# Attention probabilities of the first 512 queries transposed on VectorE in 32x32 blocks and moved by SBUF-to-SBUF transfers, with two waits of TensorE placed elsewhere

## The edit

For `qt` 0 to 3 TensorE's 16 transposes, and the two copies out of PSUM, are left out. In their place VectorE, after normalising a tile, transposes its 32x32 blocks from `s_p` into a new buffer `s_tb` (16 KB, over the ring's buffers 0 and 1). After the fourth tile 16 transfers on SyncE's queue carry `s_tb` to `s_pt`, each from 32 partitions to 32 partitions, in runs of 128 elements of bf16 (256 bytes), 512 runs a transfer. `px` of the first 512 queries waits for all of them, and so do the loads of chunks 21 and 22 into these two buffers. The first 512 queries stand in another order within `s_pt`, and ScalarE's copies of P·X put them back (`context`). The first tile's scores begin with the key blocks 2 and 3, and the wait for the last two evictions of G 31 moves from before its first matmul to before the 16th. In the feed-forward part the matmul that sums `s_tp` moves from behind unit 0 to behind unit 1, and ScalarE's copy of `norm_transposed(7)` ahead of the copy to `s_t`.

```diff
+    s_tb = sb("s_tb", 64 * 128, BF16, CH)
+    tb_w = s_tb[:, :].rearrange("p (b t s) -> p b t s", t=4, s=32)
+    tb_r = s_tb[:, :].rearrange("p (c g n) -> p c g n", g=4, n=128)
...
         def key_blocks(qt):
-            return (0, 1, 2, 3) if qt < 2 else (2, 3, 0, 1)
+            return (0, 1, 2, 3) if qt == 1 else (2, 3, 0, 1)
...
+                if k in (21, 22):
+                    g.wait_ge(d_pt, 16 * 16)
...
+            s.wait_ge(dv_tb, 4)
+            for a in range(4):
+                for g in range(4):
+                    s.dma_start(pt_v[32 * g:32 * g + 32, :, a * 128:a * 128 + 128], tb_r[32 * a:32 * a + 32, :, g, :]).then_inc(d_pt, 16)
             s.wait_ge(pe_s, 32)
...
                 if qt == 0:
-                    t.wait_ge(ev_t0, 32)
-                    t.wait_ge(ev_t1, 32)
+                    t.wait_ge(ev_t0, 31)
+                    t.wait_ge(ev_t1, 31)
...
                     for c in range(DC):
+                        if qt == 0 and i == 0 and c == DC - 1:
+                            t.wait_ge(ev_t0, 32)
+                            t.wait_ge(ev_t1, 32)
...
-                if qt:
+                if qt > 4:
                     transposes(qt - 1)
...
             def px(G, qb):
                 k = G // 2
                 chunk_ready(k)
-                t.wait_ge(ac_tr, 4 * qb + 4)
-                t.wait_ge(dv_tr, 4 * qb + 4)
+                if qb:
+                    t.wait_ge(ac_tr, 4)
+                    t.wait_ge(dv_tr, 4)
+                else:
+                    t.wait_ge(d_pt, 16 * 16)
...
-                    if u == 0:
+                    if u == 1:
                         t.wait_ge(ac_l1, 5 * hf + 4)
                         mm(b1, s_sm[:, :], s_tp[:, :], True, True).then_inc(pe_l1, 1)
...
-                if qt >= 2:
-                    a.wait_ge(pe_tr, 2 * (qt - 1))
+                if qt >= 6:
+                    a.wait_ge(pe_tr, 2 * (qt - 5))
+                elif qt >= 2:
+                    a.wait_ge(dv_tb, qt - 1)
...
+            def context(G):
+                a.activation(px_v[:, G - 32, 0:512].rearrange("p (t a s) -> p a t s", t=4, a=4),
+                             bank(2 * pair(G)).rearrange("p (a t s) -> p a t s", t=4, a=4), AF.Copy).then_inc(ev_t0, 1)
...
                 if hf == 0:
                     norm_transposed(6)
+                    norm_transposed(7)
                 a.wait_ge(pe_l1, 2 * hf + 2)
                 a.activation(s_t[:, :], bank(b1), AF.Copy).then_inc(ac_l1, 1)
-                if hf == 0:
-                    norm_transposed(7)
...
-                if qt:
+                if qt > 4:
                     transposed(qt - 1)
...
+                if qt < 4:
+                    v.wait_ge(dv_n, qt + 1)
+                    v.transpose(tb_w[:, :, qt, :], s_p[qt % 2][:, :].rearrange("p (b s) -> p b s", s=32)).then_inc(dv_tb, 1)
```

More of the change, by code:

```diff
@@ L195, in build_program @@
         d_bo, d_bd, d_sd = S("d_bo"), S("d_bd"), S("d_sd")
+        d_pt = S("d_pt")
         d_q, d_su = SS("d_q", NQ), SS("d_su", 2)
@@ L212, in build_program @@
         dv_rs, dv_n, dv_tr, dv_h, dv_bn, dv_mv, dv_rstd = (S(n) for n in ("dv_rs", "dv_n", "dv_tr", "dv_h", "dv_bn", "dv_mv", "dv_rstd"))
-        dv_x, dv_q, dv_d, dv_nmr, dv_y = (S(n) for n in ("dv_x", "dv_q", "dv_d", "dv_nmr", "dv_y"))
+        dv_x, dv_tb, dv_q, dv_d, dv_nmr, dv_y = (S(n) for n in ("dv_x", "dv_tb", "dv_q", "dv_d", "dv_nmr", "dv_y"))
         po_b, po_d = S("po_b"), S("po_d")
@@ L292, in prog_sync @@
                 s.dma_start(s_h[t][:, :], xres[t * 128:(t + 1) * 128, :]).then_inc(d_xr[t], 16)
-            s.wait_ge(pe_tr, 16)
+            s.wait_ge(pe_tr, 8)
             s.dma_start(s_bo[:, :], bo[:].partition_broadcast(128)).then_inc(d_bo, 16)
@@ L417, in prog_pe @@
                 for i, kb in enumerate(key_blocks(qt)):
-                    if qt >= 2 and i == 2:
-                        t.wait_ge(ac_tr, qt - 1)
-                        t.wait_ge(dv_tr, qt - 1)
+                    if qt >= 6 and i == 2:
+                        t.wait_ge(ac_tr, qt - 5)
+                        t.wait_ge(dv_tr, qt - 5)
                     for c in range(DC):
+                        if qt == 0 and i == 0 and c == DC - 1:
+                            t.wait_ge(ev_t0, 32)
+                            t.wait_ge(ev_t1, 32)
                         m = mm(4 * (qt % 2) + kb, qk_v[:, c, qt * 128:(qt + 1) * 128],
@@ L440, in prog_pe @@
             px(32, 0)
-            t.wait_ge(ac_tr, 7)
-            t.wait_ge(dv_tr, 7)
+            t.wait_ge(ac_tr, 3)
+            t.wait_ge(dv_tr, 3)
             px(33, 0)
@@ L618, in transposed @@
             def transposed(qt):
-                a.wait_ge(pe_tr, 2 * qt + 1)
+                a.wait_ge(pe_tr, 2 * (qt - 4) + 1)
                 a.activation(pt_v[:, 0:8, qt * 128:(qt + 1) * 128], bank16(4 * (qt % 2)), AF.Copy).then_inc(ac_tr, 1)
@@ L630, in prog_act @@
                              accum_out=s_sum[:, qt:qt + 1]).then_inc(ac_exp, 1)
-                if 0 < qt < 7:
+                if 4 < qt < 7:
                     transposed(qt - 1)
+            def context(G):
+                a.activation(px_v[:, G - 32, 0:512].rearrange("p (t a s) -> p a t s", t=4, a=4),
+                             bank(2 * pair(G)).rearrange("p (a t s) -> p a t s", t=4, a=4), AF.Copy).then_inc(ev_t0, 1)
             for G in range(32, 34):
                 a.wait_ge(pe_t0, G + 1)
-                a.activation(px_v[:, G - 32, 0:512], bank(2 * pair(G)), AF.Copy).then_inc(ev_t0, 1)
+                context(G)
             transposed(7)
@@ L685, in transposed @@
             def transposed(qt):
-                v.wait_ge(pe_tr, 2 * qt + 2)
+                v.wait_ge(pe_tr, 2 * (qt - 4) + 2)
                 v.tensor_copy(pt_v[:, 8:16, qt * 128:(qt + 1) * 128], bank16(4 * (qt % 2) + 1)).then_inc(dv_tr, 1)
```

## What the kernel has to compute

```python
qkv = einsum('bsh,oh->bso', x, w_qkv) + b_qkv          # x: (4, 2048, 2048)
q, k, v = split(qkv, 3, axis=-1)
probs = softmax(einsum('bqh,bkh->bqk', q, k) / sqrt(2048), axis=-1)
out = einsum('bsh,oh->bso', einsum('bqk,bkh->bqh', probs, v), w_out) + b_out
x = layernorm(x + out)
w_up = dequant4bit(w_up_q, w_up_scale).T               # 2048 x 8192, scale per 64
x2 = relu(x @ w_up + b_up + x @ w_up_lora_a @ w_up_lora_b)
w_down = dequant4bit(w_down_q, w_down_scale).T
y2 = x2 @ w_down + b_down + x2 @ w_down_lora_a @ w_down_lora_b
x = layernorm(x + y2)
```

## Baseline

| | |
|---|---|
| median of 3 runs | 1619.94 us (1619.9 to 1697.83) |
| the profiled execution | 1619.57 us; its slowest core's span 1618.0 us |
| spans of the 8 cores | 1614.4 to 1618.0 us, granted clock 0.997 to 0.999 |
| busy share of the span | TensorE 99%, VectorE 50%, ScalarE 13%, GpSimd 8% |
| chain that ended last | TensorE 98%, DMA 1%, all others 0% |
| DMA share, in tenths, slices of 40 us from 283 and from 324 us | 0 and 1 |

### One profiled run, no edit

How to read it: one execution, slowest core, us unless ns; L and a number is a source line. 1 busy time by engine, 2 the same in 40 slices (tenths; PEclk the granted TensorE clock), 3 DMA queues, 4 the chain that set the end, 5 groups by cost and what they waited for, 6 DMA issues and landing times.

```text
span 1618.0 us, 19863 instructions; the slowest of 8 cores (1614.4 to 1618.0 us)
## 1 busy us (share of the span) xinstructions
PE 1594.8 (99%) x7876; PEld 724.0 (45%) x7876; DVE 811.4 (50%) x619; ACT 217.9 (13%) x286; POOL 132.7 (8%) x124
## 2 busy tenths in 40 slices
PE   7999999999999999999999999999999999999997
PEld 3444444444444444544444444444444444444443
DVE  2221012331111124658886657777766666799932
ACT  2000001220001100342321100000141212100001
POOL 7011000000403100003330000000000000000000
PEclk9999999999999999999999999999999999999999
DMA  9969931016465522012334222232254332323301
GB/s 142 161 109 162 166 70 24 1 41 152 74 128 127 105 52 59 27 48 83 104 93 119 84 70 74 66 86 77 88 153 141 91 95 85 91 92 111 99 33 78
DMA packets 63995, 148.03 MB, mean 91 GB/s; under 512 B 7968, under 2 KB 18336, under 8 KB 57760
## 3 DMA queue, kind: packets, MB, share of 16 engines
q0 software_dynamic: 14080, 51.26, 19.5%
q1 hardware_dynamic: 48672, 89.20, 18.3%
q10 hardware_dynamic: 1152, 6.29, 1.1%
HBM read 189.59 MB, written 8.39 MB: 122 GB/s over the span
## 4 chain that ended last, share of the span: by engine, by line
PE 98%; DMA 1%; DVE 0%; issue 0%; ACT 0%; POOL 0%; DVEq 0%; ACTq 0%; POOLq 0%
PE ps L330 96%; DMA s_ch<-wq 1%; PE ps L404 0%; PE ps L542 0%; PE ps L464 0%; PE ps L526 0%; PE ps L536 0%; PE ps L394 0%; POOL s_xq L247 0%; POOL s_ch L248 0%; ACT s_tp L653 0%; DVE s_bn L715 0%; ACT s_h L599 0%; PE ps L505 0%; ACT s_xt L589 0%
## 5 line engine op out<-in xcount | busy, mean ns | idle before, releaser
L330 PE MATMUL ps<-s_xt,s_w 128*128 128x512 bf16 x2048 | 447.3, 380 | 0.0
L703 DVE SCALAR_TENSOR_TENSOR s_w<-s_q,s_su 128x2048 bf16<-128x2048 int8 x128 | 318.1, 2499 | 125.5 <-PE ps L330 120.4
L330 PEld LDWEIGHTS ps<-s_xt,s_w 128*128 128x128 bf16 x2048 | 199.3, 98 | 245.9 <-issue 10.0
L709 DVE SCALAR_TENSOR_TENSOR s_w<-s_q,s_sd 128x2048 bf16<-128x2048 int8 x112 | 254.2, 2288 | 76.4 <-PE ps L330 76.4
L330 PE MATMUL ps<-s_w,s_x2a 128*128 128x512 bf16 x896 | 194.9, 379 | 0.0
L330 PE MATMUL ps<-s_w,s_x2b 128*128 128x512 bf16 x896 | 194.5, 379 | 0.0
L330 PEld LDWEIGHTS ps<-s_w,s_x2b 128*128 128x128 bf16 x896 | 87.7, 98 | 105.7
L330 PEld LDWEIGHTS ps<-s_w,s_x2a 128*128 128x128 bf16 x896 | 87.1, 98 | 106.1 <-issue 2.0
L330 PE MATMUL ps<-s_xq,s_ch 128*128 128x512 bf16 x512 | 113.4, 383 | 11.9 <-DMA s_ch<-wq 10.4
L330 PE MATMUL ps<-s_qt,s_ch 128*128 128x512 bf16 x512 | 111.9, 379 | 0.0
L330 PE MATMUL ps<-s_ch,s_ctx 128*128 128x512 bf16 x512 | 111.5, 379 | 0.0
(11 more groups left out here) (94 smaller groups left out, 830.9 us busy)
## 6 DMA issues: line engine op xcount, KB each, us to landing
s_q<-upq SPq DMA_DIRECT2D x128, 256.0 KB, 2.7
s_q<-dnq SPq DMA_DIRECT2D x128, 256.0 KB, 2.6
s_ch<-wk POOLq DMA_DIRECT2D x8, 1024.0 KB, 31.6
s_ch<-xn POOLq DMA_DIRECT2D x8, 1024.0 KB, 9.7
s_h<-xres SPq DMA_DIRECT2D x8, 1024.0 KB, 14.9
s_ch<-wv POOLq DMA_DIRECT2D x8, 1024.0 KB, 9.6
s_ch<-wo POOLq DMA_DIRECT2D x8, 1024.0 KB, 10.0
s_su<-ups SPq DMA_DIRECT2D x64, 128.0 KB, 2.1
```

The source lines that it names most:

```text
L330: return t.matmul(bank(b), w, x, start=first, stop=last)
L703: v.scalar_tensor_tensor(wu_v[n % NW], qu_v[p % NQ], 7.5, s_su[k % 2][:, (i % 2) * 128:(i % 2) * 128 + 128].unsqueeze(1).to_broadcast([128 ...
L709: v.scalar_tensor_tensor(ld_v[n - LAST] if n >= LAST else wd_v[n % NW], qd_v[p % NQ], 7.5, s_sd[:, db * 512:(db + 1) * 512].unsqueeze(1).t ...
```

## Forecast, written ahead of the run

TensorE, busy 99% of the span and 98% of the chain, was taken to bound the kernel; 3.6, 1.0 and about 2.1 us leave its stream, sum 6.7 us, giving 1613.5 us, range 1611 to 1621.

## Measured

The kernel needs nearly the same time, 0.45% less.

| | before | after |
|---|---|---|
| median | 1619.95 us (8 runs) | 1612.57 us (8 runs) |
| ratio of the times | | 0.9955, 95% interval 0.9944 to 0.9966 |
| the profiled execution | 1619.57 us | 1613.1 us |
| its slowest core's span | 1618.0 us | 1611.5 us |

What follows compares the result with a forecast made beforehand.

Steps and rivals of the forecast that it cites:

- 64 transposes of four tiles: TensorE's stream: 16 transposes a tile hold it 0.89 us; leaving them out for four tiles saves 3.6 us.
- wait ahead of the first score: TensorE before the first score: the idle 0.94 us goes, 1.0 us with the pipeline's refill.
- wait ahead of the low-rank sum: TensorE in the feed-forward part: the idle 2.10 us goes as unit 1 runs meanwhile, about 2.1 us.
- TensorE's losses count one for one: Whole kernel: whatever leaves TensorE's stream shortens the time, if no new wait replaces it; sum 6.7 us.
- the copies and block transposes nothing: ScalarE and VectorE: copies saved lie off the chain, VectorE idles most of each 14.7 us tile; both count nothing.
- the transfers fit: Between the fourth tile's normalising and P·X: 8192 packets of 256 bytes fit in 36 us, or miss by little.
- The start: Transfers: fourth tile normalised at 316.8 us before, near 313 after; block transpose 2 to 3 us; transfers start near 316.
- The price: Transfers: the queue's mean packet took 97 ns at 1.8 KB; 256-byte packets should cost less, up to 70 ns fits.
- The way to a slower kernel: Transfers at 97 ns a packet take 50 us, end near 366; P·X waits 14 us; 1627 us, under 2% slower.

## Looking back

### Why the prediction was right

The main cause of the 7.4 us (1619.95 to 1612.57 us): TensorE, which is 99% busy and nearly the whole chain that ended last, lost three pieces of its stream, and nothing new waits in their place. From its first key matmul to its last low-rank matmul it took 1482.61 us on five cores and 1484.30 us on three before, and 1475.67 us on all eight after. The three pieces account for all of it, and each is shown by a run that undid it or did the rest alone. The two moved waits together are worth about as much as the transposes, and more where the clock had fallen:

| piece | forecast | measured |
|---|---|---|
| 64 transposes of four tiles | 3.6 us | 3.57 us (the two waits moved alone: 1479.24 us, 1616.12 us in time) |
| wait ahead of the first score | 1.0 us | 1.10 us (put back alone: 1476.77 us, 1614.5 us in time) |
| wait ahead of the low-rank sum | 2.1 us | 2.26 us on six cores, 3.95 us on two (put back alone: 1477.93 and 1479.62 us, 1617.00 us in time) |

- **That TensorE's losses count one for one, and the copies and block transposes nothing: right.** The three measured pieces add up to 6.93 us where no clock falls, and 8.62 us where it does; the stretches differ by 6.94 and 8.63 us. The measured 7.4 us lies between; which core is the slowest depends on its start and its clock, and both differ by execution.
- **The third piece was mis-sized.** The forecast took the idle 2.10 us and no more. After this idle time the granted clock is at 0.50, the lower of its two levels, on three of eight cores in the kernel before, and the 16 matmuls behind it take 5.14 us instead of 3.45 us. With the wait put back alone the fall came back on two of eight cores; with ten matmuls put into the same wait it came on none of eight. Read for each core in every execution counted, the mean granted clock was 0.997 or less in 19 of 64 readings of the first of these kernels and in 1 of 56 of the second (a fall takes about 0.001 off this mean). So the fall answers to the idleness and not to the place or the wait; that so few low means come by chance is very unlikely. That two clock levels exist and that recent activity of the engine picks one is what the Trainium skill states (TensorE: Matmul & The Clock Gate, Part 1); the levels 1.00 and 0.50 in these rows agree. Why three cores and not eight fell, at the same 2.10 to 2.11 us of idle time, no run here settles. That the forecast of 1613.5 us still lies within 1 us of the time is in part luck, since it left out a cost of 1.69 us on some cores.
- **That the transfers fit: right, with two numbers wrong, both on the careful side.** The start: the forecast, and the rows that it read, took the line at 316.06 us for the fourth tile's normalising. It is the fifth's: the eight such lines of the kernel before start at 258.07, 271.89 and 286.65 us, and the fourth at 301.36 us, in this line of VectorE's timeline before; a tile takes 14.7 us with its transposes:

```profile
301.36 0.75 DVE L783 TENSOR_SCALAR s_p<-s_p,s_rs 128x2048 bf16<-128x2048 bf16 x1
```

  After, the transfers went out from 303.0 us and had 50 us, not 36. The price: a packet of 256 bytes took 24.9 ns of an engine, where the forecast had 97 ns as the queue's mean and 70 ns as the most that would still fit; all 16 transfers were issued and landed within 17 us, and SyncE's issuing, 0.78 us each, alone makes 12.5 us of it.
- **The way to a slower kernel (1627 us, by 97 ns a packet) was not near.** An engine had 512 packets, or 528 with all that the trace counts (8448 / 16). At 97 ns they make 50 to 51 us and end at 353 to 354 us, about where P·X began, at 353.29 us: by this estimate even that price would have cost 1 us or a little more, not 14. The mean of a queue whose packets are seven times larger was no price for these. Their packets were cheaper, their bytes were not: 256 bytes in 24.9 ns are 10 GB/s for an engine, against 19 GB/s by the queue's mean before. The two differ in the memory that they read too (SBUF here, HBM for most of the queue's packets before), so no run here shows what the size alone does.

### What to carry to other kernels

On a kernel whose one engine is the whole chain, sum what leaves that engine's stream, stage by stage, between the starts of the same instructions in both traces; such sums held here to 0.01 us, where spans of cores scatter by microseconds. Price an idle time of TensorE by the matmuls behind it too, on every core: where the granted clock behind it is 0.50, the wait costs more than it lasts (here 3.95 us for 2.10). Before a deadline is read from a line, count the repetitions: a line one tile late moved it by 14.7 us.

### What the runs showed of the hardware

- After 2.10 to 2.11 us of idle time TensorE's granted clock fell to 0.50 on 5 of 16 cores (two profiled executions), and cost 1.69 us there; on none of 16 after 0.94 us, and on none of 8 where ten matmuls filled the longer wait. With equal idle times the clock fell on one core and not on another. A core's mean granted clock was 0.997 or less in 19 of 64 readings with the idle time and in 1 of 56 with it filled.
- SBUF to SBUF transfers of 256-byte runs moved 2.1 MB within 17 us, at 24.9 ns a packet on each of 16 engines.
- VectorE's transpose of 32x32 blocks took 2.31 us for 128x2048 bf16, three times the 0.75 us of the multiplication by a scalar over the same data.
